# Ones written on chip, sums ahead of products in the first projections, and scan products one tile ahead

### Which function is being tuned?

```
x = layer_norm(feat_patch, ln_w, ln_b) @ in_proj_W.T          # 2048 -> 96
x = silu(conv1d(x, conv_w, 3 taps) + conv_b)
dbc = x @ x_proj_W.T                                          # -> delta_r, B, C
delta = softplus(delta_r @ dt_proj_W.T + dt_proj_b) * 0.001
state = exp(delta * A) * state + delta * B * x                # the scan, per time step
y = sum_n(state * C) + x * D
out = y @ out_proj_W.T + residual
```

### Which lines change?

Three constants that came by DMA are written by VectorE. The pieces of the first two chunks are ordered anew, part of the third chunk's pieces move into the first chunk's scan, x is loaded for later chunks in a new place, and in the first two chunks the `s_dBu` of the next tile is issued before the scan of this one (three buffers instead of two).

```diff
+        for i, v in enumerate(CVALS):
+            e.memset(cconsts_sb[:, i:i + 1], v)
+        e.memset(ones96bf[:], 1.0)
+        e.memset(ones128[:], 1.0).then_inc(v_ms, 1)
-        e.wait_ge(k_in, 48)
+        e.wait_ge(k_in, 32)
...
# TensorE
+        e.wait_ge(v_ms, 1)
+        ip_s(0, 0)
         e.wait_ge(v_wr, 1)
         e.matmul(pb[4][:, 0:96], ones128[:], Wsum[:], start=True, stop=True).then_inc(p_cs, 1)
+        ip_q(0, 0)
+        ip_s(0, 1)
+        ip_q(0, 1)
+        ip_w(0, 0)
+        ip_w(0, 1)
+        ip_s(0, 2)
+        ip_q(0, 2)
+        ip_w(0, 2)
         e.wait_ge(k_const, 16 * NCONST)
         for k in range(KC):
             m = e.matmul(pb[3][0:96, 0:1], inpT_f32[:, 96 * k:96 * (k + 1)], lnb_sb[:, k:k + 1],
                          start=(k == 0), stop=(k == KC - 1))
         m.then_inc(p_c0, 1)
-        for i in range(9):
-            ip_part(0, i)
+        ip_s(0, 3)
+        ip_q(0, 3)
+        ip_w(0, 3)
         e.wait_ge(v_xhsq, 1)
...
-        for i in range(9, 12):
-            ip_part(0, i)
-        for i in range(6):
-            ip_part(1, i)
+        for q in range(4):
+            ip_s(1, q)
+        for q in range(4):
+            ip_w(1, q)
         e.wait_ge(v_c, 1)
         e.wait_ge(k_castc, 96)
         xproj(0)
         dtproj(0)
         sel_b(0)
-        for i in range(6, 9):
-            ip_part(1, i)
         e.wait_ge(v_h, 2)
         for j in range(NJ):
             scan_in(0, j)
-            if j == 0:
-                ip_w(1, 3)
-                ip_s(1, 3)
-            elif j == 1:
-                ip_q(1, 3)
+            if j < 2:
+                ip_q(1, 2 * j)
+                ip_q(1, 2 * j + 1)
+            elif 3 <= j < 7:
+                ip_s(2, j - 3)
+            elif j == 7:
+                ip_w(2, 0)
...
             elif j == 11:
                 r1(0)
+                ip_w(2, 1)
         sel_c(1)
         for j in range(NJ):
             scan_in(1, j)
             if j >= 2:
                 y_sum(1, j - 2)
-            ip_part(2, j)
+            if j < 2:
+                ip_w(2, j + 2)
+            elif j % 2 == 0 and j < 10:
+                ip_q(2, j // 2 - 1)
...
# VectorE, chunks 0 and 1 (2 and 3 keep the old order)
+            if j == 0:
+                scan_u(c, 0)
+            if j < NJ - 1:
+                scan_u(c, j + 1)
+            scan_x(c, j)
+            if j:
+                scan_s(c, j - 1)
+            if j == NJ - 1:
+                scan_s(c, j)
...
# GpSimd's DMA issues
+        e.wait_ge(p_ip, 4)
+        e.wait_ge(p_sx, 4)
+        e.wait_ge(v_sq, 4)
+        load_x(2)
         for dst, src in [(outTbf, outT_h), (identbf, ident_h), (routerTbf, routerT_h)]:
             e.dma_start(out=dst, in_=src).then_inc(k_late, 16)
         load_gu(0)
...
         load_x(3)
-        load_gu(3)
+        for L in range(1, NGR):
+            load_gu(L)
```

More of the change, by code:

```diff
@@ L59, in _host_shared @@
     g["ident"] = np.eye(128, dtype=np.float32)
[L60 to L65, removed]
     rw = inp["L0_ffn_router_weight"]
@@ L126, in build_program @@
     ident_h = din("ident", (128, 128))
-    cconsts_h = din("cconsts", (128, 7))
-    ones128_h = din("ones128", (128, 128))
-    ones96bf_h = din("ones96bf", (128, 96), BF16)
     routerT_h = din("routerT", (128, 128))
@@ L145, in build_program @@
     cconsts_sb = at("s_cconsts", (128, 7), F32, BASEA)
-    for _i, _v in enumerate([EPS, INV_D, -INV_D, -0.5,
-                             float(np.float32(1.0) + np.float32(1e-5)),
-                             float(np.float32(1e-5) * np.float32(1e-5)), GUARD]):
+    CVALS = [EPS, INV_D, -INV_D, -0.5, float(np.float32(1.0) + np.float32(1e-5)),
+             float(np.float32(1e-5) * np.float32(1e-5)), GUARD]
+    for _i, _v in enumerate(CVALS):
         nc.const_aps.register(F32, _v, cconsts_sb[:, _i:_i + 1])
@@ L192, in build_program @@
     Wsum = puth("s_Wsum", (128, 96), F32)
+    dBu2 = puth("s_dBu2", (128, 512), F32)
     xcb = [at(f"s_xcb{i}", (128, 16 * 512), BF16, Q0 + (112 + 16 * i) * K) for i in range(2)]
@@ L285, in build_program @@
     LNB = float(np.float32(1e-5) * np.float32(1e-5))
-    k_in, k_const, k_castc, k_late, k_selR = [sem(n) for n in ("k_in", "k_const", "k_castc", "k_late", "k_selR")]
+    v_ms, k_in, k_const, k_castc, k_late, k_selR = [sem(n) for n in ("v_ms", "k_in", "k_const", "k_castc", "k_late", "k_selR")]
     d_x = [sems(f"d_x{b}_", 4) for b in range(2)]
@@ L364, in build_program @@
     N0R = base(2)
-    SQ_ACT = [(2, 0), (2, 1), (3, 0), (2, 2), (3, 1), (2, 3), (3, 2), (3, 3)]
+    SQ_ACT = [(2, 0), (2, 1), (3, 0), (2, 2), (2, 3), (3, 1), (3, 2), (3, 3)]
     def sq_done(e, c, q):
@@ L377, in xsq_of, with dBu_of @@
     def xsq_of(c, q):
-        return xsq3[q] if c == 3 else xsq[q % 2]
+        return xsq3[q] if c % 2 else xsq[q % 2]
     def sq_bank(c):
         return pb[4] if c == 3 else pb[2]
+    def dBu_of(c, n):
+        return (dBu_b + [dBu2])[n % 3] if c < 2 else dBu_b[n % 2]
     def pr_of(m):
         return pr_b[m % 2] if m < 12 else prC[m % 4]
-    NCONST = 9
+    NCONST = 7
     def ex_buf(G):
@@ L403, in ip_s @@
         def ip_s(c, q):
+            e.wait_ge(d_x[c % 2][q], 16 * (c // 2 + 1))
             if q == 0 and c:
@@ L732, in square @@
             e.wait_ge(d_x[c % 2][q], 32)
-            if c == 2:
-                e.wait_ge(p_sq, 4 * c + q - 1)
+            e.wait_ge(p_sq, 8 if c == 3 or q < 2 else 4 * c + q - 1)
             e.activation(xsq_of(c, q)[:], xq(c, q), AF.Square).then_inc(a_sq, 1)
@@ L926, in act_program @@
             elif j == 5:
+                square(2, 3)
+            elif j == 6:
                 square(3, 1)
-            elif j == 6:
-                square(2, 3)
             elif j == 8:
@@ L1119, in square @@
             e.wait_ge(d_x[c][q], 16)
-            if 4 * c + q >= 2:
-                e.wait_ge(p_sq, 4 * c + q - 1)
-            e.tensor_mul(xsq[q % 2][:], xq(c, q), xq(c, q)).then_inc(v_sq, 1)
+            if c == 0 and q >= 2:
+                e.wait_ge(p_sq, q - 1)
+            e.tensor_mul(xsq_of(c, q)[:], xq(c, q), xq(c, q)).then_inc(v_sq, 1)
         def var(c):
@@ L1177, in dus, with scan_u @@
                                    ALU.mult, ALU.mult).then_inc(v_du, 1)
-        def scan(c, j):
+        def scan_u(c, j):
             n = 12 * c + j
@@ L1183, in scan, with scan_s, scan_x @@
                 e.wait_ge(a_Bp, c + 1)
-            e.tensor_mul(dBu_b[n % 2][:], pb[5 + n % 2][:, :], Bp_b[c % 2][:]).then_inc(v_dbu, 1)
+            if c < 2 and n >= 3:
+                e.wait_ge(v_xs, n - 2)
+            e.tensor_mul(dBu_of(c, n)[:], pb[5 + n % 2][:, :], Bp_b[c % 2][:]).then_inc(v_dbu, 1)
+        def scan_s(c, j):
+            n = 12 * c + j
+            e.wait_ge(v_xs, n + 1)
+            e.tensor_copy(state_cols[:, j:j + 1], xs_b[n % 2][:, 511:512]).then_inc(v_st, 1)
+        def scan_x(c, j):
+            n = 12 * c + j
             e.wait_ge(a_dA, n + 1)
             e.wait_ge(v_dbu, n + 1)
-            if c:
-                e.wait_ge(v_st, n - 11)
+            if n >= 2:
+                e.wait_ge(v_st, n - 1)
             if c == 2 and j == 0:
@@ L1192, in scan @@
                 e.wait_ge(g_pr, 12 * (c // 2) + j - 1)
-            e.tensor_tensor_scan(xs_b[n % 2][:], dA_b[n % 2][:], dBu_b[n % 2][:],
+            e.tensor_tensor_scan(xs_b[n % 2][:], dA_b[n % 2][:], dBu_of(c, n)[:],
                                  state_cols[:, j:j + 1] if c else 0.0, ALU.mult, ALU.add).then_inc(v_xs, 1)
-            e.wait_ge(v_xs, n + 1)
-            e.tensor_copy(state_cols[:, j:j + 1], xs_b[n % 2][:, 511:512]).then_inc(v_st, 1)
+        def scan(c, j):
+            if c >= 2:
+                scan_u(c, j)
+                scan_x(c, j)
+                scan_s(c, j)
+                return
+            if j == 0:
+                scan_u(c, 0)
+            if j < NJ - 1:
+                scan_u(c, j + 1)
+            scan_x(c, j)
+            if j:
+                scan_s(c, j - 1)
+            if j == NJ - 1:
+                scan_s(c, j)
         def y_out(c):
@@ L1312, in dve_program @@
         square(0, 1)
+        square(0, 2)
+        e.wait_ge(k_castc, 96)
+        e.tensor_mul(xhsq[:], xh_bf[:], xh_bf[:]).then_inc(v_xhsq, 1)
+        square(0, 3)
         e.wait_ge(k_const, 16 * NCONST)
@@ L1327, in dve_program @@
         e.tensor_mul(tc(T_EH), tc(T_C0), F_ML).then_inc(v_c, 1)
[L1328 to L1331, removed]
         e.wait_ge(p_h, 1)
@@ L1597, in pool_program @@
         load_gu(0)
[L1598 to L1602, removed]
+        e.wait_ge(p_ip, 8)
         e.wait_ge(p_sx, 8)
@@ L1647, in sp_program @@
     def sp_program(e):
-        for dst, src in [(inpT_f32, inpT_h), (lnw_sb, lnw_h), (ones128, ones128_h)]:
+        for dst, src in [(inpT_f32, inpT_h), (lnw_sb, lnw_h)]:
             e.dma_start(out=dst, in_=src).then_inc(k_in, 16)
-        for dst, src in [(lnb_sb, lnb_h), (ones96bf, ones96bf_h), (cconsts_sb, cconsts_h), (flags_sb, flags_h),
```

(2 more changed lines are left out.)

### What did one profiled run look like?

The page is one execution under the profiler, slowest core; times in us unless marked ns, Lnnn a source line. Parts: engine busy times, 40 slices in busy tenths (PEclk is TensorE's granted clock), DMA queues, the critical chain, the costliest instruction groups (busy, mean ns, idle before and its releaser), DMA issues.

```text
span 1765.0 us, 19682 instructions; the slowest of 8 cores (1752.8 to 1765.0 us)
## 1 busy us (share of the span) xinstructions
PE 1651.8 (94%) x7648; PEld 750.4 (43%) x7648; DVE 505.9 (29%) x686; ACT 287.4 (16%) x454; POOL 98.4 (6%) x156
## 2 busy tenths in 40 slices
PE   5586997899999999999999999999999999999976
PEld 3133433344444444444444444444444444444432
DVE  3777775301310130122103201311130022102225
ACT  1467632500010000000000000000000000000314
POOL 2030130000000000000000000000000000000000
PEclk9687998899999999999999999999999999999998
DMA  9936685554353325425443533454325424643675
GB/s 151 193 90 154 137 138 117 124 98 84 57 96 72 72 48 105 85 49 90 78 80 61 100 72 72 72 90 78 72 48 101 84 56 99 116 75 63 104 189 215
DMA packets 24186, 171.32 MB, mean 97 GB/s; under 512 B 4448, under 2 KB 4576, under 8 KB 7328
## 3 DMA queue, kind: packets, MB, share of 16 engines
q0 software_dynamic: 17632, 135.01, 43.5%
q1 hardware_dynamic: 6464, 35.05, 5.7%
HBM read 288.28 MB, written 16.78 MB: 173 GB/s over the span
## 4 chain that ended last, share of the span: by engine, by line
PE 87%; DVE 4%; DMA 3%; issue 3%; ACT 2%; POOL 0%; DVEq 0%; ACTq 0%; SPq 0%; POOLq 0%
PE big L549 54%; PE big L570 27%; PE big L495 1%; DMA out<-s_x2eA 1%; DMA s_xtB<-xtok 1%; PE big L407 1%; DVE s_xs L1193 1%; PE big L399 1%; PE big L418 1%; PE big L473 1%; DMA s_o<-ones 1%; PE big L484 0%; DVE s_dBu L1184 0%; ACT s_z4T L854 0%; DMA s_x2eA<-x_stash 0%
## 5 line engine op out<-in xcount | busy, mean ns | idle before, releaser
L549 PE MATMUL big<-s_z4T,s_gubuf 128*128 128x512 bf16 x4608 | 1008.5, 381 | 5.0 <-ACT s_z4T L854 5.0
L549 PEld LDWEIGHTS big<-s_z4T,s_gubuf 128*128 128x128 bf16 x4608 | 451.4, 98 | 555.7 <-issue 20.6
L570 PE MATMUL big<-s_wdbuf,s_h 128*128 128x512 bf16 x2304 | 506.5, 382 | 9.2 <-DVE s_h L1275 9.2
L570 PEld LDWEIGHTS big<-s_wdbuf,s_h 128*128 128x128 bf16 x2304 | 227.1, 99 | 287.9 <-issue 20.6
L1275 DVE TENSOR_TENSOR s_h<-big,s_gs 128x512 bf16<-128x512 f32 x136 | 94.0, 691 | 823.7 <-PE big L549 800.1
L1056 ACT ACTIVATE s_gs<-big 128x512 bf16<-128x512 f32 x133 | 79.3, 597 | 1192.1 <-PE big L549 1192.0
L1300 DVE TENSOR_TENSOR s_facc<-big,s_facc 128x1024 f32<-128x1024 f32 x96 | 117.6, 1225 | 217.6 <-PE big L570 217.6
L1559 POOL DMA_DIRECT2D s_gubuf<-Wgu x80 | 42.6, 533 | 957.4 <-PE big L549 957.4
L1193 DVE TENSOR_TENSOR_SCAN s_xs<-s_dA,s_state,s_dBu 128x512 f32<-128x512 f32 x36 | 47.6, 1321 | 8.1 <-DVE s_dBu L1184 7.2
L813 ACT ACTIVATE s_dA<-big,s_A 128x512 f32<-128x512 f32 x48 | 32.9, 685 | 45.4 <-PE big L473 30.0
L1562 POOL DMA_DIRECT2D s_wdbuf<-Wdn x20 | 10.8, 538 | 502.4 <-PE big L570 479.4
(11 more groups left out here) (190 smaller groups left out, 527.3 us busy)
## 6 DMA issues: line engine op xcount, KB each, us to landing
s_gubuf<-Wgu POOLq DMA_DIRECT2D x80, 1024.0 KB, 8.9
s_wdbuf<-Wdn POOLq DMA_DIRECT2D x20, 2048.0 KB, 15.8
s_xcb<-xTc POOLq DMA_DIRECT2D x16, 512.0 KB, 20.8
x_stash<-s_mrA SPq DMA_DIRECT2D x6, 1024.0 KB, 14.3
s_xtA<-xtok SPq DMA_DIRECT2D x4, 1024.0 KB, 11.8
s_xtB<-xtok SPq DMA_DIRECT2D x4, 1024.0 KB, 7.7
s_x2eA<-x_stash SPq DMA_DIRECT2D x4, 1024.0 KB, 6.6
out<-s_x2eA SPq DMA_DIRECT2D x4, 1024.0 KB, 7.3
```

The source lines that it names most:

```text
L549: m = e.matmul(slot[q_of(n)][:, 512 * up:512 * up + 512], gubuf[L % NGR][:, 2048 * up + 128 * kk:2048 * up + 128 * kk + 128], z4T[g][:, 51 ...
L570: m = e.matmul(slot[q_of(n)][:, 512 * b:512 * b + 512], h_sb[g][:, 512 * k + 128 * (tt % 4):512 * k + 128 * (tt % 4) + 128], wdbuf[G % 2][ ...
```

### What were the times without the change?

| | before |
|---|---|
| time, median of 3 | 1766.53 us |
| profiled execution | 1766.56 us, its slowest core's span 1765.0 us |
| PE busy | 1651.8 us, 94% of the span |
| DVE busy / ACT busy / POOL busy | 505.9 / 287.4 / 98.4 us |
| first scan starts / last scan of the second chunk starts | 59.05 / 122.85 us |
| first feed-forward matmuls in the chain of waits | 172.94 us |
| `s_dBu` (L1184), mean of one | 690 ns |

### Did it help?

The edit cost 0.96% of the run time.

The changed kernel takes 1781.38 us (median of 4 runs, 1780.59 to 1786.05), the kernel before in the same session 1766.8 us. The ratio is 1.0096, 95% interval 1.0082 to 1.0111: slower by some 15 to 17 us, three times the forecast and above its range. (Medians are of all runs; the ratios leave out runs that were disturbed by a lower clock on one die.)

What follows compares the result with a forecast made beforehand. From 173 us on TensorE fills the time unchanged; before that a chain of waits counts, its scans on VectorE. Start 0, first chunk 1 us gained, second scan 6 us lost: 5 us slower, 1772 us, 8 times in 10 within 1763 to 1780.

Steps and rivals of the forecast that it cites:

- The main cause: Second chunk's scan: tile j waits through other engines for scan of j-2, 6.1 us per two tiles with a piece.
- the price of the ring: Second chunk's scan: four two-tile steps with a piece, one without and the last tile, some 31.5 us where 27.4 stood.
- The first chunk: First chunk's scan: three pieces leave the path, two sums of squares enter it; 1 us gained.
- the hidden hand-overs: First chunk's scan: some 0.25 us a tile gained, given back at tiles where ScalarE has other work.
- The start: Before the first statistics: gate opens 3.6 us earlier, x stream and moved bias matmuls offset it; 0, give or take 2 us.
- The hand-over and the tail: Start of the second chunk's scan: loses about 2 us more; the forecast gave no term for the tail.
- The other side: Start's 3.6 us reaches first scan, hand-overs saved, second scan keeps 2.5 us a tile: 1760 us; faster by over 0.2%: 0.22.

### Why was the prediction right in direction and wrong in size?

**The main cause, as forecast.** The kernel became slower, 1.0096 of the time before, because issuing the next tile's product before this tile's scan makes the scan wait on a ring: scan of tile j-2, GpSimd's product, TensorE's sum over states, the spread of tile j+1, VectorE's product of j+1, scan of j. Before, the same ring spanned three tiles and VectorE set the pace at 2.5 us a tile; after, it spans two. On the slowest core the second chunk's scan, from first to last start, went from 27.4 to 38.6 us. With the old order put back in the second chunk alone, the kernel took 1.0017 of the time before, and that chunk's scan 28.2 us. With everything kept and only the sum over states placed one tile later in TensorE's queue, so that the ring spans three tiles again, the scan took 26.4 us and the time was 1.0020.

The Trainium skill, in "PSUM — Partial Sum Buffer", section "Engine vs sequencer instructions", says that TensorE's matmuls start and complete in program order and that the VectorE, ScalarE and GpSimd queues are strict FIFO. This case's trace agrees: the last input that the spread at 120.44 us waits for, ScalarE's decay, was done at 114.96 us, and the spread still started only behind the sum ahead of it, which waited 3.35 us for GpSimd and began at 116.95 us.

**The step that failed: the price of the ring.** The forecast put the second chunk's scan at 31.5 us, 4.1 us more than before, from durations at the higher clock. That price holds where the clock holds: in the kernel before with the tile ahead alone, five cores at 0.98 to 0.99 of the clock took 31.75 us. In the changed kernel the scan took 11.2 us more than before on the slowest core: some 7 of the 12 us by which the stages passed the forecast lie here, the rest in the first chunk and the tail below. Two cores came near the forecast (32.8 and 32.9 us, granted clock 0.92 over 30 us), two lay between, and four took 38.6 us at 0.77 to 0.78, where the sum and the piece behind it took 1.99 and 1.91 us instead of 1.07 and 1.03. These four also have the longest spans, 1775.6 to 1779.4 us against 1765.4 to 1773.5 us, and the metric is the slowest core. So the forecast left out that TensorE could run this stage at its lower clock, and on the ring that costs time.

How much of it the clock caused is not isolated by a run of its own. For it speaks that the cores' times follow the order of their clocks, and that the ring's matmuls took nearly twice as long at the lower clock. But a longer ring also leaves TensorE idle for longer, so the two can feed each other. The lower clock alone does not make the stage long: with the sum one tile later, a core at 0.89 took 26.5 us where those at 1.00 took 26.4. Nor is it shown that the thinner queue (half of this stage's pieces had moved away) brought the clock down.

In the kernel before with the tile ahead alone, the time was 1.0058, some 10 us more. On its slowest core 4.4 us of that lie in the second chunk's scan, 2.3 us in the hand-over to it and 2.9 us in the first chunk.

**The first chunk: wrong in sign.** The forecast gave it 1 us of gain. It read three pieces on the way to the first scan from the slowest core, where 6.28 us lay between the last front-end step and that scan; six of the eight cores had 3.23 us, so there was little to take away. What was added is on all cores: the first scan now waits for tile 1's product behind two sums of squares, 6.1 to 7.3 us. From first to last scan the chunk took 33.1 us instead of 31.5, and 32.7 in the kernel before with the tile ahead alone, so the hidden hand-overs were more than given back; by which wait was not followed. Together the slowest core lost 1.75 us and the median of the cores 4.9 us. Taking the tile ahead out of the first chunk too brought the time from 1.0017 to 0.9999.

**The start: right.** The forecast counted 0, give or take 2 us, since the x stream and the bias matmuls would use up the earlier start. VectorE started 2.85 us earlier (8.60 against 11.45 us), and the first chunk's front end ended 0.2 us earlier on the slowest core, 1 us in the median of cores. Where the rest went was not separated. Three things show in the trace: ahead of the last x piece's square VectorE waited for another transfer until 28.55 us (29.77 us before), the bias matmuls stood ahead of the last pieces, and TensorE's granted clock over the first 44 us was 0.84 instead of 0.96.

**The hand-over and the tail.** About 2 us were forecast for the second chunk's start; 2.25 us were measured. Not forecast: the last two scans follow each other by 1.5 us, GpSimd gets two products in a row, and the step after the scan came 1.45 us later.

**The other side did not occur.** It was that the earlier start reaches the first scan, the hand-overs are saved, the second chunk keeps 2.5 us a tile, and the time is 1760 us. With no tile ahead at all, the rest of the change measured 0.9999 (0.9988 to 1.0009).

### What carries over to other kernels?

Before moving work one tile ahead on one engine, follow the whole ring through the other engines' queues and count over how many tiles it closes: its time divided by that number is the new pace where nothing else is slower, and a hand-over saved on the engine that seemed to be the limit (0.25 us a tile here) can make the ring a tile shorter. When a step goes one tile ahead on one queue, look at the queue of its producer: what waits there for an earlier tile (here the sum, ahead of the spread) has to go one tile back. That one shift took the time from 1.0096 to 1.0020. Price the ring at both levels of TensorE's clock if its matmuls lie on it: the same steps took 5.98 us for two tiles at one and 9.54 us where the lower clock and a held-up product came together. And read what a stage costs on all cores, since the slowest core of the whole run need not be typical of the stage.

### What did the runs show of the hardware?

The scan on VectorE and the product on GpSimd hold each other up, and which one pays went by which started first. A scan that began 0.29 us after a product took 1.94 us instead of 1.27 us (108.59 against 108.30 us), when the product still had 0.86 us to go; a product that began 0.05 us after a scan took 2.18 us instead of 1.15 us (137.97 against 137.92 us, the product of the last tile but one of the second chunk in the changed kernel). The records show the blocked time as part of the instruction's duration. The Trainium skill, in "SBUF — State Buffer", section "Who interferes with whom", says that a VectorE instruction with two SBUF inputs contends with a GpSimd instruction that reads SBUF, that the port pair they share is an exclusive lock, and that issue order decides who blocks. The trace agrees for the scan, with the numbers above.

One program, on one chip and in one execution, had cores whose second scan differed by 5.8 us (32.83 and 38.61 us), with granted clocks of 0.92 and 0.77 over the same 30 us. Both cores met the same 3.35 us wait for GpSimd, after which the sum over states took 1.07 us on the first and 1.99 us on the second: TensorE was at 2.4 GHz on the one and at 1.2 GHz on the other. The second had entered the stage lower: its first sum of the chunk took 1.99 us, the other's 1.07 us. What put them at different levels before that was not tried.
